# Attention with experts on one core: the product with the values moved behind the group's last scores, and the turned sums and the projection moved to later groups

### What is the reference?

```python
xn = _layernorm(x, axis=-1)
# attention, per batch and head (Dh = 8)
scores = jnp.einsum('bthd,bshd->bhts', q, k) * scale
scores = jnp.where(key_mask, scores, -jnp.inf)
attn = jax.nn.softmax(scores, axis=-1)
out = jnp.einsum('bhts,bshd->bthd', attn, v).reshape(B, T, C)
a = out @ wo_w.T + wo_b
# experts, for the rows that the router gave to each
h = jax.nn.gelu(jnp.einsum('ecd,edh->ech', exp_batches, c_fc) + fc_bias, approximate=False)
exp_out = jnp.einsum('ech,ehd->ecd', h, c_proj) + proj_bias
x = x + a + jnp.einsum('nec,ecd->nd', cb_weight, exp_out)
```

### What was edited?

On TensorE, a group's order was: scores 0, first pair ahead, scores 1, second pair ahead, scores 2, values of the group before, (turned sums, turned attention, or projection), scores 3. It becomes: scores 0, first pair ahead, scores 1, scores 2, second pair ahead, (turned sums, turned attention, or projection), scores 3, values of the group before. The attention is turned in group 3 of the next batch instead of group 2, and projected in group 5 instead of group 3. For the batch before the experts, the projection comes after them. On VectorE, the high part of the maxima is written by a product with ones in place of a copy. The waits before turning and projecting go by recorded counts in place of fixed distances.

```diff
+TURNED_AT, PROJECTED_AT = 3, 5
...
@@ ScalarE, group
-                    if i == 3 and g == 2 and not first:
+                    if i == 3 and g == TURNED_AT and not first:
                         take_attnT()
...
@@ VectorE, scores_max
-                    chained(nc.vector.tensor_copy(nmhl[q][:, :, 0, :], by_head))
+                    by_one = ones[:, None, 0:TT].to_broadcast([P, QUAD, TT])
+                    chained(nc.vector.tensor_tensor(nmhl[q][:, :, 0, :], by_head, by_one, ALU.mult))
...
@@ VectorE, group
-                if g == 3 and not first:
+                if g == PROJECTED_AT and b > 0:
                     take_out(b - 1)
...
@@ TensorE
                 done(turned(lambda k: pv_s[:, k * P:(k + 1) * P], free()[:, 0, :]))
-
-            def project(x_since):
-                pe.wait_ge(s_xd, x.value(-x_since))
+                sums_at[0] = d.value()
+
+            def project():
+                pe.wait_ge(s_xd, attn_at[0])
...
-            def attn_turned(since=2):
-                pe.wait_ge(s_dd, d.value(-since))
+            def attn_turned():
+                pe.wait_ge(s_dd, sums_at[0])
                 filled(turned(lambda k: attn[:, k, :], next_x()))
+                attn_at[0] = x.value()
...
@@ TensorE, group
                 scores(b, g, 0)
                 ahead(0)
                 scores(b, g, 1)
+                scores(b, g, 2)
                 ahead(1)
-                scores(b, g, 2)
+                if g == 1 and not first:
+                    output_sums(b - 1, 1)
+                if g == TURNED_AT and not first:
+                    attn_turned()
+                if g == PROJECTED_AT and b > 0:
+                    project()
+                if g == GROUPS + 1:
+                    output_sums(b, 0)
+                scores(b, g, 3)
                 if g > 0:
                     with_v(b, g - 1)
                 elif first:
                     keep_clock(3)
                 else:
                     with_v(b - 1, GB - 1)
-                if g == 1 and not first:
-                    output_sums(b - 1, 1)
-                if g == 2 and not first:
-                    attn_turned()
-                if g == 3 and not first:
-                    project(4)
-                if g == GROUPS + 1:
-                    output_sums(b, 0)
-                scores(b, g, 3)
```

More of the change, by code:

```diff
@@ L70 @@
 D_TURN = GB * 2 + 3
-D_EXPERTS_FROM = D_FIRST + EXPERTS_AFTER * D_TURN + D_TURN
+D_EXPERTS_FROM = D_FIRST + EXPERTS_AFTER * D_TURN + D_TURN - 1
 GROUPS_BEFORE = (EXPERTS_AFTER + 1) * GB + 4
 def taken_out(b):
-    return D_FIRST + (b + 1) * D_TURN + (E * D_EXPERT if b > EXPERTS_AFTER else 0)
+    return D_FIRST + (b + 1) * D_TURN + 2 * (PROJECTED_AT - 3) + (E * D_EXPERT if b >= EXPERTS_AFTER else 0)
 class Count:
@@ L100, in x_filled @@
     experts_before = E * HC * NCH if n >= GROUPS_BEFORE else 0
-    attn_turned = (n - 2) // GB if n >= 2 else 0
+    attn_turned = (n - TURNED_AT) // GB if n >= TURNED_AT else 0
     return 1 + 4 * (n + 1) + (n + 3) // 4 + attn_turned + experts_before
@@ L1021, in project @@
                 done(last)
-            def attn_turned(since=2):
-                pe.wait_ge(s_dd, d.value(-since))
+            def attn_turned():
+                pe.wait_ge(s_dd, sums_at[0])
                 filled(turned(lambda k: attn[:, k, :], next_x()))
+                attn_at[0] = x.value()
+            sums_at, attn_at = [0], [0]
             def group(b, g, last=False, first=False):
@@ L1148, in turn @@
                     output_sums(b, 1)
-                    attn_turned(0)
-                    project(0)
+                    attn_turned()
+                    project()
                     return
```

### What did one profiled run look like?

The page is one execution under the profiler, slowest core; times in us unless marked ns, Lnnn a source line. Parts: engine busy times, 40 slices in busy tenths (PEclk is TensorE's granted clock), DMA queues, the critical chain, the costliest instruction groups (busy, mean ns, idle before and its releaser), DMA issues.

```text
span 617.6 us, 9625 instructions
## 1 busy us (share of the span) xinstructions
PE 562.1 (91%) x3468; PEld 294.8 (48%) x3468; DVE 403.3 (65%) x577; ACT 381.5 (62%) x775; POOL 244.5 (40%) x249
## 2 busy tenths in 40 slices
PE   3877999999999999998999889989999999999993
PEld 2543443343343343347878878888334333334331
DVE  5978899989989989971111211122898997898602
ACT  3661077777777877875552255424877875777772
POOL 2888538856555000020100111010577666456600
PEclk9997899999999999999999999999999997999997
DMA  7885452232222111422343234411322222422020
GB/s 186 245 257 163 165 215 68 68 90 70 76 81 73 40 44 30 115 62 60 107 123 96 72 88 118 124 42 41 90 56 71 72 62 56 121 65 59 3 87 17
DMA packets 57759, 56.77 MB, mean 92 GB/s; under 512 B 8816, under 2 KB 44656, under 8 KB 57712
## 3 DMA queue, kind: packets, MB, share of 16 engines
q1 hardware_dynamic: 51920, 42.25, 24.4%
q0 software_dynamic: 5792, 13.90, 7.4%
HBM read 29.91 MB, written 25.69 MB: 90 GB/s over the span
## 4 chain that ended last, share of the span: by engine, by line
PE 60%; DVE 21%; ACT 13%; DMA 3%; issue 2%; SPq 1%; DVEq 0%; ACTq 0%
PE bPV L1000 16%; PE bX L984 16%; PE bD L1095 12%; DVE nmax L781 12%; ACT hid L665 6%; PE bD L961 6%; ACT probs L637 5%; PE bPV L1128 3%; DMA stacks<-hid 2%; DVE hid L725 1%; PE bD L1019 1%; PE bX L1080 1%; DVE attn L800 1%; PE bX L1084 1%; PE bX L1081 1%
## 5 line engine op out<-in xcount | busy, mean ns | idle before, releaser
L781 DVE TENSOR_REDUCE nmax<-bD 128x2 f32<-128x1024 f32 x256 | 300.0, 1217 | 40.1 <-PE bD L961 38.6
L637 ACT ACTIVATE probs<-bX 128x512 f32<-128x512 f32 x512 | 268.5, 600 | 83.4 <-PE bX L984 82.8
L984 PE MATMUL bX<-QK 27*128 27x512 f32 x512 | 175.4, 466 | 5.6 <-ACT probs L637 1.6
L961 PE MATMUL bD<-QK 25*128 25x512 f32 x512 | 141.1, 482 | 9.2 <-DVE nmax L781 4.4
L1000 PE MATMUL bPV<-probs,v_aug 128*32 128x512 f32 x1024 | 137.5, 608 | 0.7 <-ACT probs L637 0.7
L984 PEld LDWEIGHTS bX<-QK 27*128 27x128 f32 x512 | 70.6, 183 | 128.3 <-ACT probs L637 115.6
L1095 PE MATMUL bD<-wpj,hid 128*128 128x128 f32 x640 | 74.9, 277 | 13.6 <-DVE xeT_lo L815 8.5
L665 ACT ACTIVATE hid<-bX,fcb 128x512 f32<-128x512 f32 (+1 forms) x96 | 55.5, 615 | 47.0 <-PE bX L1084 46.5
L526 POOL TENSOR_TENSOR wfc_hi<-wfc,ones 128x512 fp32r<-128x512 f32 x8 | 10.2, 1270 | 184.0 <-DMA pjb<-in_pjb 184.0
L961 PEld LDWEIGHTS bD<-QK 25*128 25x128 f32 x512 | 58.6, 185 | 48.6 <-DVE nmax L781 27.9
L1095 PEld LDWEIGHTS bD<-wpj,hid 128*128 128x128 f32 x640 | 72.6, 192 | 16.5 <-issue 16.5
(11 more groups left out here) (108 smaller groups left out, 479.7 us busy)
## 6 DMA issues: line engine op xcount, KB each, us to landing
stacks<-hid SPq DMA_DIRECT2D x16, 512.0 KB, 5.0
QK<-stacks SPq DMA_DIRECT2D x128, 64.0 KB
slot_x<-hid POOLq DMA_DIRECT2D x10, 512.0 KB, 3.2
xe<-slot_x SPq DMA_DIRECT2D x8, 640.0 KB, 4.6
slot_y<-ye SPq DMA_DIRECT2D x8, 640.0 KB, 4.3
QK<-stacks SPq DMA_DIRECT2D x128, 36.0 KB
acc<-in_x SPq DMA_DIRECT2D x8, 256.0 KB, 5.1
QK<-nmT SPq DMA_DIRECT2D x128, 4.0 KB
```

Of the source, the lines that this page charges most:

```text
L637: taken(nc.scalar.activation(probs[:, (g % 2) * 4 + i, :], next_x()[:], ACT.Exp, scale=SCALE))
L781: nc.vector.tensor_reduce(nmax[q][:, k, 2 * pair:2 * pair + 2], bank()[:], AX.X, ALU.max, negate=True).then_inc(s_dd, 1)
L961: last = nc.tensor.matmul(to[:, n, :], Q[u][q][rows_used, k * P:(k + 1) * P], K[u][q][rows_used, :], start=True, stop=True)
L984: filled(nc.tensor.matmul(next_x()[:], K[u][q][rows_used, j * P:(j + 1) * P], Q[u][q][rows_used, :], start=True, stop=True))
```

### How fast was the old version?

| | before |
|---|---|
| median of 3 runs | 619.44 us (619.11 to 633.13) |
| the profiled execution, its own time | 619.44 us |
| its span in the trace | 617.6 us |
| mean granted TensorE clock | 0.977 of full speed |
| TensorE matmuls busy | 562.1 us (91%) |
| VectorE busy | 403.3 us (65%) |
| ScalarE busy | 381.5 us (62%) |
| GpSimd busy | 244.5 us (40%) |
| reductions to maxima (line 781) | 256 of 1217 ns mean, 300.0 us |
| exponentials (line 637) | 512 of 600 ns mean, 268.5 us |

### Faster or slower?

Change in run time: +22.7%.

The changed kernel takes 770.63 us in the median of 12 runs (751.68 to 802.20), the kernel before, run beside it, 628.08 us (611.31 to 655.62). The ratio is 1.227, 95% interval 1.216 to 1.238: slower by 23%. (Every ratio here compares, of each kernel, only its executions within 1.5% of its fastest, so it need not be the quotient of the medians.) The profiled execution took 751.68 us, 132 us more than the 619.44 us of before.

What follows compares the result with a forecast made beforehand. The prediction took a TensorE-ScalarE loop of 2.60 us per plain group to bound the attention, unchanged by the reordering. It summed 619.4 + 12 (waits) - 3 (product with ones) = 628 us, 80% range 612 to 636.

Steps and rivals of the forecast that it cites:

- the sum itself: Whole kernel: 619.4 us before, plus 12 us for new waits, minus 3 us for the product with ones, giving 628 us.
- the loop of waits between TensorE and ScalarE: Plain attention groups: 0.60 us exponential, 0.49 scores, 0.99 values, 0.47 next scores; turned but unshortened, staying at 2.60 us.
- the turned sums would wait for the first reduction: Groups with turned sums: TensorE waits for the first maxima's reduction, uncovered by values; 0.5 us more for each of 15.
- The projection was given 0.5 to 1 us more: Batch boundaries: the 1.16 us projection also stands in a maxima group, adding 0.5 to 1 us at each.
- about 12 us: Attention groups: total loss forecast for the 15 turned sums and the projections at batch boundaries.
- The product with ones: VectorE's copy: its slow cases, 2.4 us at most against a 0.175 us median, go away, gaining about 3 us.
- The way to the other side: Attention groups: loop breaks, VectorE's 2.36 us sets 128 groups, each gaining 0.24 us; about 590 us; faster by over 2%: 0.12.

### Why was the prediction wrong?

The forecast was 628 us (612 to 636), within 2% as the likeliest. It came out at 770.63 us, 23% slower.

**The main cause.** The change put the turned sums and the projection ahead of the product with the values. There TensorE stands empty for about 0.9 us until VectorE has reduced the group's first maxima, a wait that the 1.0 us of values covered before. With these waits the granted clock of TensorE dropped from 2.4 to 1.2 GHz and stayed there for long, and with it a plain group (one without turned maxima, turned sums, turned attention or projection) went from 2.67 to 4.12 us. The mean clock was 0.767 instead of 0.977. That these waits carry it is shown by the changed kernel with only the turned sums, the turned attention and the projection (and ScalarE's copy of the turned attention) moved behind the values: 625.83 us, ratio 1.012 instead of 1.227. The waits do not make the whole 23% alone: with TensorE's order of before and only these three put ahead of the values, so that plain groups have no hole, the kernel took 701.75 us, ratio 1.104. The rest comes with the 0.2 us hole that the new order leaves in every plain group, which without the waits raises the ratio only from 0.990 to 1.012. That the clock is the way of the loss is shown by the changed kernel with products of zeros added in its holes: more work, no wait removed, and 657.00 us, at a mean clock of 0.964 in the profiled execution. The Trainium skill, "TensorE: Matmul & The Clock Gate", section "What's actually happening", says that the clock has these two levels and that a monitor of TensorE's activity picks between them; the traces agree, with 1.00 and 0.50 in nearly all windows.

**The step that failed** was the sum itself: it took every duration on TensorE from the kernel before, 0.99 us for the values and 0.49 us for the scores, and added only the new waits. It asked how long TensorE would stand empty, and not what its clock would do then, and it had no hole in the plain groups, where the new order leaves one of 0.2 us. The page of before had the sign: in the attention its clock row is nines, but for a 7 in the 34th slice (510 to 525 us) and one in the last. From 508.4 us VectorE's copy of the maxima took 2.42 us, behind it TensorE had gaps of 0.42 and 0.39 us waiting for reductions, and the clock was at half from about 515 to 522 us. The executions of the kernel before also differ by it: beside the experiments they ran from 612.71 us at a mean clock of 0.986 to 654.44 us at 0.906. So a kernel with a mean clock of 0.977 was close to losing it.

**What held.** The forecast said that moving the values turns the loop of waits between TensorE and ScalarE, which sets a plain group, but does not shorten it. That was right: from values to values 2.66 us, against 2.60 us. The 0.06 to 0.07 us more was not in the sum, and it is 128 x 0.07 = 9 us. That the turned sums would wait for the first reduction, with the values no longer as cover, was right in mechanism and in size: 0.5 us more for each was forecast. At full clock the group with them takes 4.34 us from values to values instead of 2.67, 1.67 us more, where the kernel before, in its timeline at 147 to 153 us, paid (2.89 - 2.60) + (3.38 - 2.60) = 1.07 us, the turned maxima included in both; that is 0.60 us more. The projection was given 0.5 to 1 us more. It waits 0.93 us at full clock, and its group takes 201.85 - 197.01 = 4.84 us, 2.17 us more than a plain one, where the kernel before paid (3.69 - 2.60) + (2.83 - 2.60) = 1.32 us for the projection at 179.65 us and the turned maxima behind it; that is 0.85 us more. For these waits together the sum had about 12 us; at full clock they come to some 15 us.

The 132 us between the two profiled executions can then be accounted for, roughly. Half clock took 349 us of the profiled execution against 28 us before, 321 us more; a plain group loses 1 - 2.67/4.12 = 35% of its time to it, which is 113 us. The longer plain groups give 9 us, 15 turned sums about 9 us and seven projections about 6 us more. Together 137 us, against the 132 us measured. The 35% is taken from plain groups and used for all, and the small gain of the product with ones is left out, so this is an estimate.

**The product with ones** was forecast to gain about 3 us by taking away slow cases of a copy. The longest case went from 2.415 to 1.149 us, the median stayed (175 and 179 ns). With the order of before and only the new groups and this product the kernel took 614.05 us, ratio 0.990 (0.981 to 0.999): a gain of the size forecast or a little above, but the runs don't part the product from the new groups.

**The way to the other side** that was named, that TensorE finds cover and VectorE's 2.36 us sets the group, did not happen in any run; the way in which the time left the range, a lower clock, was not among the cases considered.

**What stays open.** Why the clock stays low for so long once it fell is not settled. In the changed kernel it was at half from 219 to 335 us, although TensorE's records filled about 9 of every 10 us there (9.08 us from 230 to 240 us), while the kernel before came back after 7 us. No run tested what ends a low stretch. Nor was it measured how much of the effect belongs to the turned sums, the turned attention and the projection each; they were always moved together.

### What carries over to other kernels?

When TensorE runs nearly without gaps, price a reordering twice: once by its waits, and once by what the holes do to the clock, since the uncovered waits here made their groups 0.6 to 0.85 us longer, some 15 us in all, and the lower clock cost an estimated 113 us. Work that waits for another engine belongs behind the longest piece that is ready, so that the piece covers the wait: with the waiting work moved back behind the 1.0 us of values, the ratio to the kernel before was 1.012 instead of 1.227. An undo experiment has to restore the order of the neighbours too: with the values alone put back, the third scores kept their new place, a plain group had a hole of 0.45 us and took 2.84 us, and the kernel was at 749.53 us, little better than 770.63 us. With the third scores put back too it took 614.05 us.

### What was not expected of the hardware?

TensorE lost its clock with no long pause at all: the largest single gap before the fall at 130.5 us was 0.96 us, others 0.5, 0.3 and 0.2 us, with 8.33 us busy from 120 to 130 us. In another place, at about 577.7 us, it fell in plain groups: in the 4 us ahead of the fall the only gaps in TensorE's records were of 0.21 us, as in these rows of the changed kernel, where the last product is already slow:

```profile
574.50 0.49 PE L986 MATMUL bX<-QK 27*128 27x512 f32 x1 [0.21 <-ACT probs L638]
...
577.16 0.50 PE L986 MATMUL bX<-QK 27*128 27x512 f32 x1 [0.21 <-ACT probs L638]
577.59 1.92 PE L1002 MATMUL bPV<-probs,v_aug 128*32 128x512 f32 x8
```

And matmuls whose result is of no use (zeros added to a bank, four of them in 1.03 us at full clock) kept the clock up: with them the ratio to the kernel before was 1.063 instead of 1.227.
